# Edge sort in short pieces between table evictions, and record scatters written out chunk by chunk

### Which function is being tuned?

```python
edge_index = jnp.stack([src, dst])
xn = _layernorm(x, axis=-1)
# inside the first layer, on xn
K = (x @ Wk + bk).reshape(-1, H, DK)
Q = (x @ Wq + bq).reshape(-1, H, DK)
V = (x @ Wv + bv).reshape(-1, H, DV)
senders, receivers = (edge_index[0], edge_index[1])
att = jnp.einsum('mhd,mhd->mh', Q[receivers], K[senders]) / np.sqrt(DK).astype(np.float32)
...
msg = att[..., None] * V[senders]
agg = jax.ops.segment_sum(msg, receivers, num_segments=N)
...
# beside it, a linear-attention mixer on the same xn
q = jax.nn.elu(q) + 1.0
k = jax.nn.elu(k) + 1.0
kv = jnp.einsum('bhnd,bhne->bhde', k, v)
```

### What was edited?

Membership is made in 5 parts of 5 groups and the running count group by group, so that a total is the last count of a group. The sort is 44 pieces, of which one stands ahead of each eviction of a table; the rows of a chunk of 52 edges are finished with that chunk. GpSimd issues the 416 scatters without a loop, straight from the sorted tiles: it waits for a chunk's rows at each 52nd, and each scatter waits for the one 16 before it, on one of 16 semaphores. The owners of the blocks come from a comparison over 25 lanes and a product by ones on TensorE instead of a comparison and a sum over 1x11000 elements. VectorE's loop over table tiles is written out, and so is a third pass of TensorE's.

```diff
+PLACE_STEPS = 8
+SORT_AHEAD = 16
+RANKED = 2 + U + NT
+BASED = RANKED + 7
+PLACED = BASED + PLACE_STEPS * SORT_C
...
-        vec.tensor_tensor(sort.member[:], sort.group[:].unsqueeze(1).broadcast_to(wide), over_edges(sort.groups[:]),
-                          ALU.is_equal).then_inc(s_k, 1)
-
-    def rank():
-        vec.wait_ge(s_k, 3)
-        vec.tensor_tensor_scan(sort.rank[:].rearrange("p g t -> p (g t)"), sort.member[:].rearrange("p g t -> p (g t)"),
-                               sort.zero[:].broadcast_to([P, NT * ET]), 0.0, ALU.add, ALU.add).then_inc(s_k, 1)
+    def member(a):
+
+        mine = slice(U * a, U * (a + 1))
+        vec.wait_ge(s_k, 2)
+        vec.tensor_tensor(sort.member[:, mine], sort.group[:].unsqueeze(1).broadcast_to([P, U, ET]),
+                          over_edges(sort.groups[:, mine], U), ALU.is_equal).then_inc(s_k, 1)
+
+    def rank(g):
+
+        vec.wait_ge(s_k, 3 + g // U)
+        vec.tensor_tensor_scan(sort.rank[:, g], sort.member[:, g], sort.zero[:].broadcast_to([P, ET]),
+                               0.0, ALU.add, ALU.add).then_inc(s_k, 1)
...
+    def reached():
+
+        vec.wait_ge(s_k, PLACED)
+        vec.scalar_tensor_tensor(sort.size[:], sort.start[:], 1.0, keep.ident[:, 0:NT], ALU.mult, ALU.mult,
+                                 accum_out=sort.mine[:]).then_inc(s_k, 1)
+        vec.wait_ge(s_k, PLACED + 1)
+        vec.tensor_scalar(sort.reached[:], sort.tiles[:], sort.mine[0:NT], None, ALU.is_ge).then_inc(s_k, 1)
...
                 pool.wait_ge(s_empty, 16)
-                pool.wait_ge(s_k, SORTED)
-
-                def body(b):
-                    for h in range(2):
-                        need(pool, s_put[h], 16 * EH * b)
-                        pool.tensor_copy(row_now[:, h, :], sort.row[:, bass.ds(EU * b + EH * h, EH)])
-                        pool.tensor_copy(rec_now[:, h, :, :], sort.rec[:, bass.ds(EU * b + EH * h, EH), :]).then_inc(s_now, 1)
-                        pool.wait_ge(s_now, 2 * b + h + 1)
-                        for k in range(EH):
-                            pool.sem_inc(s_go, 1)
-                            pool.indirect_dma_start(
-                                io["slots"], bass.IndirectOffsetOnAxis(ap=row_now[:, h, k:k + 1], axis=0), rec_now[:, h, k, :], None,
-                            ).then_inc(s_put[h], 16)
-                passes(pool, EB, body)
+
+                for e in range(ET):
+                    if e % SORT_W == 0:
+                        pool.wait_ge(s_k, BASED + PLACE_STEPS * (e // SORT_W + 1))
+                    need(pool, s_put[e % SORT_AHEAD], 16 * (e // SORT_AHEAD))
+                    pool.indirect_dma_start(
+                        io["slots"], bass.IndirectOffsetOnAxis(ap=sort.row[:, e:e + 1], axis=0), sort.rec[:, e, :], None,
+                    ).then_inc(s_put[e % SORT_AHEAD], 16)
...
-                def order(n):
+                def order(k):
+
+                    if k == 0:
+                        keys()
+                    elif k < 1 + U:
+                        member(k - 1)
+                    elif k < 19:
+                        rank(2 * (k - 6))
+                        if k < 18:
+                            rank(2 * (k - 6) + 1)
+                    elif k == 19:
+                        totals()
+                    elif k == 22:
+                        bases(pcnt[:, 0:NT], pcnt[:, NT:2 * NT])
+                    elif 23 <= k < 23 + 2 * SORT_C:
+                        if k % 2 == 1:
+                            place((k - 23) // 2)
+                        else:
+                            placed((k - 23) // 2)
+                    elif k == 23 + 2 * SORT_C:
+                        reached()
+                    elif k == 27 + 2 * SORT_C:
+                        owners(pcnt[0:1, 2 * NT:2 * NT + ST])
...
-                        if isinstance(n, int) and n < 2 * U:
-                            order(n)
                         for w in range(3):
+                            order(3 * n + w)
                             vec.wait_ge(s_mm, 3 * n + w + 1)
...
-                        if isinstance(n, int) and n == 3:
+                        if isinstance(n, int) and n == 7:
                             group_counts()
+                        if isinstance(n, int) and n == 14:
+                            reached_counts()
```

More of the change, by code:

```diff
@@ L229, in sort_keys, with over_edges, keys @@
 def sort_keys(vec, s_k, s_key, s_cnt, sort, keep):
[L232 to L237, removed]
+    def over_edges(x, groups):
+        return x.unsqueeze(2).broadcast_to([P, groups, ET])
+    def keys():
         vec.wait_ge(s_key, 48)
@@ L253, in totals @@
-    def totals():
[L254 to L258, removed]
+    def member(a):
[3 more added lines that the diff above has]
+                          over_edges(sort.groups[:, mine], U), ALU.is_equal).then_inc(s_k, 1)
@@ L260, in bases @@
+    def rank(g):
+        vec.wait_ge(s_k, 3 + g // U)
+        vec.tensor_tensor_scan(sort.rank[:, g], sort.member[:, g], sort.zero[:].broadcast_to([P, ET]),
+                               0.0, ALU.add, ALU.add).then_inc(s_k, 1)
+    def totals():
+        vec.wait_ge(s_k, RANKED)
+        vec.tensor_copy(sort.total[:], sort.rank[:, :, ET - 1]).then_inc(s_k, 1)
     def bases(before, count):
+        at = RANKED + 1
         vec.wait_ge(s_cnt, 1)
         vec.tensor_scalar(sort.padded[:], count, P - 1.0, None, ALU.add).then_inc(s_k, 1)
-        vec.tensor_tensor(sort.base[:], before, sort.upto[:, 0:NT], ALU.subtract).then_inc(s_k, 1)
@@ L264, in bases @@
-        vec.wait_ge(s_k, 8)
+        vec.wait_ge(s_k, at + 1)
         vec.tensor_scalar(sort.padded[:], sort.padded[:], -P, None, ALU.bitwise_and).then_inc(s_k, 1)
-        vec.wait_ge(s_k, 10)
+        vec.wait_ge(s_k, at + 2)
         vec.tensor_copy(sort.size[:], sort.padded[:]).then_inc(s_k, 1)
-        vec.wait_ge(s_k, 11)
+        vec.wait_ge(s_k, at + 3)
         vec.tensor_tensor_scan(sort.start[:], sort.size[:], sort.zero[:].broadcast_to([P, NT]), 0.0, ALU.add, ALU.add).then_inc(s_k, 1)
-        vec.wait_ge(s_k, 12)
+        vec.wait_ge(s_k, at + 4)
@@ L271, in bases @@
         vec.tensor_tensor(sort.start[:], sort.start[:], sort.size[:], ALU.subtract).then_inc(s_k, 1)
-        vec.wait_ge(s_k, 13)
-        vec.scalar_tensor_tensor(sort.base[:], sort.base[:], -1.0, sort.start[:], ALU.add, ALU.add).then_inc(s_k, 1)
+        vec.wait_ge(s_k, at + 5)
+        vec.scalar_tensor_tensor(sort.base[:], before, -1.0, sort.start[:], ALU.add, ALU.add).then_inc(s_k, 1)
     def place(c):
         cols = slice(SORT_W * c, SORT_W * (c + 1))
-        at = 14 + 3 * c
+        at = BASED + PLACE_STEPS * c
@@ L283, in place @@
         vec.tensor_tensor(sort.work[:], sort.work[:], sort.member[:, :, cols], ALU.mult).then_inc(s_k, 1)
-        vec.wait_ge(s_k, at + 2)
[L285 to L295, removed]
-        vec.wait_ge(s_k, at + 4)
-        vec.scalar_tensor_tensor(sort.row[:], sort.hi[:], 1.0 / P, sort.pos[:], ALU.mult, ALU.add).then_inc(s_k, 1)
@@ L299, in owners @@
[L299 to L310, removed]
@@ L312, in sort_keys, with rows @@
-    return member, rank, totals, bases, place, rows, owners
+    def rows(c):
+        cols = slice(SORT_W * c, SORT_W * (c + 1))
+        at = BASED + PLACE_STEPS * c + 2
+        vec.wait_ge(s_k, at)
+        vec.tensor_reduce(sort.pos[:, cols], sort.work[:].rearrange("p g t -> p t g"), AX, ALU.add).then_inc(s_k, 1)
+        vec.wait_ge(s_k, at + 1)
+        vec.tensor_copy(sort.hi[:, cols], sort.pos[:, cols]).then_inc(s_k, 1)
+        vec.wait_ge(s_k, at + 2)
+        vec.tensor_scalar(sort.lane[:, cols], sort.hi[:, cols], P - 1, None, ALU.bitwise_and).then_inc(s_k, 1)
+        vec.tensor_scalar(sort.hi[:, cols], sort.hi[:, cols], -P, None, ALU.bitwise_and).then_inc(s_k, 1)
+        vec.wait_ge(s_k, at + 4)
+        vec.tensor_scalar(sort.pos[:, cols], sort.lane[:, cols], float(ST), None, ALU.mult).then_inc(s_k, 1)
+        vec.wait_ge(s_k, at + 5)
+        vec.scalar_tensor_tensor(sort.row[:, cols], sort.hi[:, cols], 1.0 / P, sort.pos[:, cols], ALU.mult, ALU.add).then_inc(s_k, 1)
@@ new lines, in reached, with owners @@
+    def reached():
[4 more added lines that the diff above has]
+        vec.tensor_scalar(sort.reached[:], sort.tiles[:], sort.mine[0:NT], None, ALU.is_ge).then_inc(s_k, 1)
+    def owners(count):
+        vec.wait_ge(s_cnt, 2)
+        vec.tensor_scalar(keep.owner[0:1], count, -1.0, None, ALU.add).then_inc(s_k, 1)
@@ L315, in front0 @@
+    return keys, member, rank, totals, bases, place, rows, reached, owners
 def front0(nc, io, keep):
@@ L333, in front0 @@
         sort.groups, sort.zero = s.sb("groups", [P, NT]), s.sb("zero", [P, 1])
-        sort.upto, sort.total, sort.base, sort.size, sort.start = (s.sb(n, [P, NT + 1 if n == "upto" else NT]) for n in (
-            "upto", "total", "base", "size", "start"))
-        row_now, rec_now = s.sb("row_now", [P, 2, EH], I32), s.sb("rec_now", [P, 2, EH, 2], I32)
```

(58 more changed lines are left out.)

### What did one profiled run look like?

How to read it: one execution, slowest core, us unless ns; L and a number is a source line. 1 busy time by engine, 2 the same in 40 slices (tenths; PEclk the granted TensorE clock), 3 DMA queues, 4 the chain that set the end, 5 groups by cost and what they waited for, 6 DMA issues and landing times. The chain is left out here.

```text
span 6000.8 us, 69829 instructions
## 1 busy us (share of the span) xinstructions
PE 4716.5 (79%) x17433; PEld 2539.8 (42%) x17434; DVE 3708.4 (62%) x9289; ACT 2085.9 (35%) x4487; POOL 3122.6 (52%) x2844
## 2 busy tenths in 40 slices
PE   5535389777768888896887897888888888888797
PEld 2212256222224444554555664444444434344373
DVE  7411022677777777534237546888888888888654
ACT  1000012222223232111223003666666666666411
POOL 0677710566656666500124204888888888888400
PEclk9767689888878888897988998989888899999798
DMA  3111211565555555404545435999998889898734
GB/s 129 45 34 45 86 34 44 152 171 168 167 142 168 163 167 162 119 23 155 177 131 178 155 133 162 204 205 204 204 201 196 199 201 203 204 204 199 176 112 139
DMA packets 363053, 894.76 MB, mean 149 GB/s; under 512 B 87050, under 2 KB 110200, under 8 KB 359205
## 3 DMA queue, kind: packets, MB, share of 16 engines
q0 software_dynamic: 212464, 648.95, 44.4%
q1 hardware_dynamic: 131151, 201.88, 9.9%
q10 hardware_dynamic: 19190, 41.03, 1.8%
HBM read 670.86 MB, written 221.22 MB: 149 GB/s over the span
## 5 line engine op out<-in xcount | busy, mean ns | idle before, releaser
L2017 POOL DMA_INDIRECT mid_acc<-m_out,m_il x416 | 697.3, 1676 | 138.0 <-issue 120.2
L724 POOL DMA_INDIRECT s_krow<-mid_att_rows,s_ix x440 | 420.4, 956 | 548.9 <-ACT s_ix L760 299.5
L2229 PE MATMUL m_pws<-m_w,m_hid 32*128 32x512 f32 x832 | 510.0, 695 | 227.0 <-DVE m_hid L2059 206.1
L2005 POOL DMA_INDIRECT m_drow<-mid_drow,m_ig x416 | 466.1, 1120 | 423.1 <-DMA m_ig<-in_dst_ix 288.0
L950 PE MATMUL m_pm<-m_vrow,m_same 128*128 128x512 f32 x880 | 558.0, 725 | 145.9 <-DVE m_vrow L893 118.9
L2237 PE MATMUL m_pm<-m_msg,m_same 128*128 128x512 f32 x832 | 530.6, 723 | 77.2 <-DVE m_msg L2096 47.2
L798 PE MATMUL s_pq<-queries_q,s_same 128*128 x880 | 497.6, 706 | 115.8 <-DVE s_krow L738 58.6
L877 POOL DMA_INDIRECT m_vrow<-mid_att_rows,m_ix x440 | 463.3, 1053 | 238.2 <-issue 127.3
L2230 PE MATMUL m_pwf<-m_w,m_hid 32*128 32x512 f32 x832 | 518.8, 706 | 0.0
L2200 PEld LDWEIGHTS m_pip<-keep_ident,m_drow 128*128 128x128 f32 x2496 | 398.8, 219 | 258.1 <-issue 249.8
L2005 POOL DMA_INDIRECT m_srow<-mid_srow,m_ig x416 | 427.3, 1027 | 126.8 <-issue 121.9
(11 more groups left out here) (389 smaller groups left out, 9119.3 us busy)
## 6 DMA issues: line engine op xcount, KB each, us to landing
x_line<-in_src_rows SPq DMA_DIRECT2D x26, 1024.0 KB, 5.2
mid_att_rows<-f_rows SPq DMA_DIRECT2D x75, 256.0 KB
mid_ys<-e_y SPq DMA_DIRECT2D x57, 256.0 KB
mid_acc<-e_zero ACTq DMA_DIRECT2D x26, 512.0 KB
g_q<-mid_qT SPq DMA_DIRECT2D x50, 256.0 KB, 4.1
g_a<-mid_acc SPq DMA_DIRECT2D x50, 256.0 KB, 2.9
mid_srow<-t_srow SPq DMA_DIRECT2D x5, 2240.0 KB
keep_w<-in_w SPq DMA_DIRECT2D x16, 512.0 KB
```

The costliest lines, as they stand in the source:

```text
L724: pool.indirect_dma_start(krow[:, k % SS, :], None, io["att_rows"][1], bass.IndirectOffsetOnAxis(ap=ix[:, k:k + 1], axis=0),).then_inc(s_g ...
L2005: pool.indirect_dma_start(row, None, table, bass.IndirectOffsetOnAxis(ap=ig[:, k // EH, n, k % EH:k % EH + 1], axis=0),).then_inc(s_g[k % ...
L2017: pool.indirect_dma_start(io["acc1"][k % NACC], bass.IndirectOffsetOnAxis(ap=il[:, k // EH, k % EH:k % EH + 1], axis=0), out[:, k % R, :], ...
L2229: pe.matmul(pws[k % 2][:], hid[0:HID, par, cols], w_2[0:HID, :], start=True, stop=True)
```

### How long did it take before?

| what | value |
|---|---|
| median of 3 runs | 6006.3 us (5979.84 to 6013.66) |
| the profiled execution | 6002.54 us, span 6000.8 us |
| TensorE products / VectorE / ScalarE / GpSimd busy | 79% / 62% / 35% / 52% of the span |
| granted TensorE clock, mean of the profiled run | 0.874 of full speed |
| scatters of records (line 433) | 416, 406.9 us busy |
| evictions of the tables (line 485) | 75, 50.3 us busy |

### What did the forecast say?

The scatters were taken to set the first stage's length: ending 100 us earlier, less 24 us for mixer tiles not yet done, gives about 80 us, passed on by later stages. Forecast 5925 us, range 5865 to 5985 us.

### Did it help?

Slower: a run takes 1.6% more time than it did.

The kernel after takes 6101.5 us (median; 6073.9 to 6110.3) beside 6005.8 us for the kernel before, over ten runs of each. The ratio is 1.0155, with a 95% interval of 1.0128 to 1.0181: slower by about 96 us. The profiled execution's span is 6111.8 us.

The account below looks back on a forecast made before the run.

Parts of the forecast that it names:

- The scatters become faster and start earlier: First stage, GpSimd: 1.28 us per scatter instead of 1.46, first chunk placed at about 145 us, end near 680, 100 us earlier.
- The scatters set the length of the stage: First stage: their earlier end shortens it, less 24 us for about two mixer tiles not done by then; about 80 us gained.
- The evictions wait for the stores of the rows: Table stage under the scatters: the evictions' 290.8 us of "remote" waiting was taken as waiting for stores of table rows.
- The copies, counts and joint waits are pure cost: GpSimd between scatters: removing two copies per eight scatters (33 us with the record copy), semaphore counts and joint wait saves time.
- The sort no longer holds up the evictions: VectorE, 24.22 of 25 us busy just ahead of the scatters, no longer delays evictions with whole sort steps.
- The way to the other side, 6065 us: Records' DMAs already set 1.46 us; a queue of 16 delays row stores, tables and mixer take 60 us more; slower: 0.08.

### Why was the prediction wrong?

The main cause: written out, GpSimd's scatters (the indirect DMAs of the edges' records) follow each other with a gap of 0.30 us and no pause, and while they do, the semaphore signals that TensorE's products are done come 22.4 us apart instead of 3.4 us. Two copies of 2 integers ahead of each scatter, into a tile that nothing reads, stretch the gap to 0.47 us; with them alone added, the kernel went from 1.6% slower than before to 4.6% faster (5718.1 us). The scatters written out in the kernel before, with nothing else of the change, made it 2.2% slower.

- *The scatters become faster and start earlier.* This step held, with smaller sizes. The first was forecast at 145 us and came at 152.1 us; 1.28 us each was forecast and the mean was 1.345 us, because a scatter's busy time rose from 0.978 to 1.034 us, which was forecast to stay (the gap of 0.30 us was read low from the rows of before, where 135.3 us over 416 is 0.33 us, but came out at 0.31 us); the end was forecast near 680 us and came at 711 us, some 67 us earlier than before instead of 100 us.
- *The scatters set the length of the stage, so that an earlier end of theirs ends it earlier.* This is the step that failed. It put the cost of denser scatters to TensorE at nothing: it took for granted that tables and mixer go on under the scatters at the pace of before, so that about two mixer tiles fewer, 24 us, would be done at their end. The pace fell to 89.6 us for a table tile. When the scatters ended, seven whole table tiles and the mixer's 25 tiles were still to do, where the kernel before had finished the tables and, at 11.8 us a tile for the 254.7 us that were left, about three mixer tiles. The tables ended 158.9 us later; the mixer, now free of scatters, took 294.7 us from there instead of 366.2 us and gave 71.5 us back. That leaves 87.4 us at the stage's end, and 96 us in the medians.
- *The evictions wait for the stores of the rows.* Wrong, and it hid the real wait. The profile said "remote", and the code holds two conditions at that place. The semaphore updates of the kernel after show each eviction under the dense scatters 0.03 us after TensorE's signal, and stores that land about 2 us after the end of their eviction; in the kernel before, 35 of the 51 evictions from the first scatter on start within 0.13 us of such a signal, and its trace lacks 11 of the 75 signals. Had the wait been read as TensorE's, the question would have been why a product is late beside scatters, and the kernel before held the answer: 3.4 us apart in some tiles, 17 to 20 us in others.
- *The copies, counts and joint waits are pure cost.* Wrong: they were the pauses. With the copies, the waits and the counts put back for every eight scatters, still without the loop, the kernel took 5967.9 us, 0.9965 of before.
- *The sort no longer holds up the evictions.* It held and was worth nothing by itself: with the old scatter loop in the kernel after, the ratio was 0.9992 (0.9976 to 1.0009). The tables ended at 597.9 us, but the scatters, waiting for all rows, ended 26 us later than before.
- *The way to the other side, 6065 us.* It named the right direction and the scatters, but by a mechanism that is not there: scatters queued up to 16 deep that delay the stores. Stores land as fast under the scatters as ahead of them, and the records' DMAs do not set 1.46 us, since written out the scatters came every 1.345 us. That 6065 us lies nearer to the measured time is luck.

The granted clock averaged 0.57 from 500 to 600 us, nearer to the lower of its two levels (1.2 and 2.4 GHz), while TensorE's records fill 14 of the 100 us. It cannot be the cause: at the lower level a product's records stand 0.86 us apart instead of 0.43 us, which makes at most 6.9 us of 3.4 us, not 22.4 us.

In the Trainium skill, the page "Perfetto Trace Analysis", section "Per-engine timelines", says that TensorE's end in a profile is estimated from the instruction's size, and that its semaphore update comes when PSUM has acknowledged all bytes. The trace agrees: records that end at 398.16 us, and signals at 430.44, 452.84 and 475.24 us.

The kernel before shows that it is the signals that come late and not the products: in a pause of 4.72 us between two scatters the signals of two products come 0.09 us apart, where a product takes 3.43 us, and 27 us after the records of the tile had ended. With the scatters alone written out, three signals came within 0.18 us of one another, after the last scatter. For the dense stretch itself it is argued from the records and not shown.

What in the chip holds the signals back stays open. The Trainium skill's page "SBUF — State Buffer", section "Who interferes with whom", names the port pair that VectorE and GpSimd share as the only place of contention; by that TensorE would feel nothing of the scatters at SBUF. No run here shows where the signals wait: 22.4 us against 3.4 us for the same product says that TensorE is held back, but not that it is at SBUF's ports, and the signals' pace goes by the number of instructions (1.40 us for each of a product's, 1.31 us for each of the transposes', which are a quarter as wide). Whether the longer gap or the copies in it give relief at 0.47 us was not tried apart (with each scatter waiting for the one before to land no copies were there, and the gap of 1.41 us was enough).

### What carries over to other kernels?

The indirect DMAs that GpSimd issued back to back here slowed what waits for TensorE several times over; before making such a stream denser, look at how far apart TensorE's semaphore signals come beside it, and if they are stretched, spread short pauses evenly between the DMAs. A wait that the profile puts down to "remote" has no known releaser: compare the semaphore updates of every condition at that place before giving it a cause. An engine that gets faster off the critical path is not free: ask which of its pauses another engine lived on.

### What did the runs show of the hardware that was not expected?

- Scatters hold back the signals of work that is done: in pauses between scatters the signals of finished products come 0.09 us apart (at 482.53 and 482.62 us, again at 507.61 and 507.70 us, in the kernel before). They still come late after the last scatter: it starts at 710.2 us in the kernel after, and the products whose records end at 669.28 us are signalled at 720.24 and 736.34 us.
- Relief comes abruptly: with gaps of 0.30 us between scatters the signal of a product (8 weight loads and 8 matmuls) takes 22.4 us, and that of four transposes (4 and 4) 10.5 us; with 0.47 us, or 1.41 us, a product's takes 3.4 us.
- Neither GpSimd's busy share nor the DMA traffic tells of it. GpSimd is busy 77.8 of 100 us in the slow stretch (500 to 600 us) and 89.4 of 100 us beside an unhindered TensorE; the DMA share in the slow stretch is 0.05.
- VectorE's evictions keep their 0.69 us throughout, and ScalarE's copies of the transposes their 0.60 us; what is late is TensorE's signals, and what waits for them.
